# Reordered first-stage loads, x in three pieces, and ternary feed-forward weights staged and rounded inside the first seven pairs

**Profile.** How to read it: one execution, slowest core, us unless ns; L and a number is a source line. 1 busy time by engine, 2 the same in 40 slices (tenths; PEclk the granted TensorE clock), 3 DMA queues, 4 the chain that set the end, 5 groups by cost and what they waited for, 6 DMA issues and landing times.

```text
span 2757.3 us, 75626 instructions
## 1 busy us (share of the span) xinstructions
PE 2527.0 (92%) x32404; PEld 2173.4 (79%) x32404; DVE 1699.7 (62%) x3035; ACT 1377.3 (50%) x2201; POOL 837.3 (30%) x854
## 2 busy tenths in 40 slices
PE   6999885499999999999999999999999976999997
PEld 3566554388888888888888888888888854999997
DVE  3467778244575575665655755756666555777775
ACT  1233434255555555555555555556555532655653
POOL 1010003234434434344344344343443401111111
PEclk9999997799999999999999999999999976999999
DMA  8876745401101100110011001001100102666664
GB/s 338 313 305 266 285 167 183 148 26 38 38 29 38 42 25 30 42 38 29 30 38 41 30 27 52 26 29 42 38 29 29 64 2 64 224 207 209 208 202 144
DMA packets 61265, 283.47 MB, mean 103 GB/s; under 512 B 5137, under 2 KB 36242, under 8 KB 46354
## 3 DMA queue, kind: packets, MB, share of 16 engines
q1 hardware_dynamic: 52818, 268.73, 26.8%
q0 software_dynamic: 8160, 10.29, 2.3%
HBM read 247.45 MB, written 33.65 MB: 102 GB/s over the span
## 4 chain that ended last, share of the span: by engine, by line
PE 60%; DVE 13%; issue 10%; DMA 6%; POOL 5%; ACT 4%; SPq 1%; DVEq 0%; POOLq 0%; ACTq 0%
PE PS L1433 7%; PE PS L1269 6%; PE PS L1257 5%; DVE mpart L1803 3%; PE PS L1246 3%; PE PS L1244 3%; PE PS L1245 3%; PE PS L1178 3%; PE PS L1429 3%; PE PS L1512 2%; PE PS L1513 2%; POOL ctx_lo L599 2%; PE PS L1514 2%; DMA unit_raw<-in_experts 2%; DVE sideB L1792 2%
## 5 line engine op out<-in xcount | busy, mean ns | idle before, releaser
L1803 DVE TENSOR_REDUCE mpart<-PS 128x1 f32<-128x802 f32 (+1 forms) x512 | 484.9, 986 | 242.5 <-PE PS L1257 241.4
L915 ACT ACTIVATE probs<-PS 128x1024 f32<-128x1024 f32 (+1 forms) x416 | 413.4, 1025 | 214.4 <-PE PS L1433 214.4
L591 POOL TENSOR_TENSOR k_lo<-probs,k_hi 128x400 fp32r<-128x400 f32 (+1 forms) x256 | 250.3, 978 | 286.1 <-ACT k_hi L838 286.1
L599 POOL TENSOR_TENSOR ctx_lo<-ctx_raw,ctx_hi 128x801 fp32r<-128x801 f32 x128 | 223.5, 1757 | 367.6 <-ACT ctx_hi L850 359.0
L1433 PE MATMUL PS<-qbd_hi,k_hi 64*128 64x256 f32 (+1 forms) x1664 | 313.3, 373 | 0.0
L1257 PE MATMUL PS<-k_hi,qbd_hi 128*128 128x512 f32 (+2 forms) x1024 | 266.8, 363 | 29.8 <-POOL ctx_lo L599 15.5
L837 ACT COPY probs<-PS 128x400 f32<-128x400 f32 (+1 forms) x256 | 126.3, 493 | 272.4 <-PE PS L1237 221.1
L1244 PE MATMUL PS<-wkv_hi,ctx_hi 128*128 128x256 f32 (+1 forms) x832 | 236.5, 284 | 0.0
L1433 PE MATMUL PS<-qbd_lo,k_hi 64*128 64x256 f32 (+1 forms) x1664 | 234.3, 278 | 0.0
L1246 PE MATMUL PS<-wkv_hi,ctx_lo 128*128 128x256 f32 (+1 forms) x832 | 234.2, 281 | 0.0
L1433 PE MATMUL PS<-qbd_hi,k_lo 64*128 64x256 f32 (+1 forms) x1664 | 234.1, 278 | 0.0
(11 more groups left out here) (318 smaller groups left out, 6259.7 us busy)
## 6 DMA issues: line engine op xcount, KB each, us to landing
unit_raw<-in_experts SPq DMA_DIRECT2D x46, 1536.0 KB, 7.0
ctxN<-in_ctxN SPq DMA_DIRECT2D x16, 3328.0 KB, 11.0
ctxT<-in_ctxT SPq DMA_DIRECT2D x16, 3204.0 KB, 11.2
ctx_raw<-in_ctxT SPq DMA_DIRECT2D x64, 801.0 KB, 4.3
slots_d<-pad_rows SPq DMA_DIRECT2D x18, 1040.0 KB, 12.4
xg<-slots_d SPq DMA_DIRECT2D x23, 260.0 KB, 2.7
x<-in_x SPq DMA_DIRECT2D x1, 2048.0 KB, 10.2
sum_d<-x SPq DMA_DIRECT2D x1, 2048.0 KB, 14.2
```

Source lines behind the costliest of these rows:

```text
L599: g.tensor_tensor(ctx_lo[:, a, cols], ctx_raw[:, cols], ctx_hi[:, a, cols].bitcast(F32), ALU.subtract).then_inc(s.ctx_lo_ready, 1)
L915: act.activation(probs[rows, t % PROBS, :], PS[rows, 1024 * (t % 2):1024 * (t % 2) + 1024], ACT.Exp).then_inc(s.pr_ready, 1)
L1803: v.tensor_reduce(mpart[:, pair, half:half + 1], PS[:, at:at + width], AX, ALU.max).then_inc(s.mx_red, 1)
```

**Starting point.**

- median of 3 runs: 2762.62 us (2757.52 to 2762.82)
- the profiled execution, time and span: 2759.04 us, 2757.3 us
- granted TensorE clock, mean: 0.964
- TensorE busy; VectorE; ScalarE; GpSimd: 92%; 62%; 50%; 30% of the span
- 0 to 27 us: DMA share, GB/s: 0.90, 358
- 27 to 52 us: DMA share, GB/s: 0.75, 303
- 95 to 118 us: DMA share, GB/s: 0.84, 330
- 185 to 208 us: VectorE busy; DMA share, GB/s: 17.29 of 23 us; 0.75, 289

**Task.**

```python
def _L0_xattn_ref(q, y, Wq, Wk, Wv):              # y: the context, 32 x 1601 x 256
    k_proj = y @ Wk
    scores = (q @ Wq) @ k_proj^T / sqrt(256)
    return softmax(scores) @ (k_proj @ Wv)
def weight_quant(w):                              # ternary weights
    scale = 1.0 / jnp.clip(jnp.mean(jnp.abs(w)), 1e-05)
    return jnp.clip(jnp.round(w * scale), -1, 1) / scale
def _L0_ffn_ref(x, w1, conv_w, conv_b, w2):       # w1 1024 x 256, w2 256 x 1024
    h = silu(depthwise_conv1d(act_quant(x) @ weight_quant(w1).T) + conv_b)
    return act_quant(h) @ weight_quant(w2).T
x = x + _L0_xattn_ref(_layernorm(x), ctx, ...)
x = x + _L0_attn_ref(_layernorm(x), ...)          # causal, one head
x = x + _L0_ffn_ref(_layernorm(x), ...)
x = x + ...                                       # three more layers: attention with 16 heads to the context,
                                                  # 16-head causal attention, a mixture of 8 experts
```

**Change tried.** The three fold weights and the first two tiles of x are loaded first, on semaphores of their own. Then come both context buffers of pair 0, the few weights that the pairs use, four more tiles of x, and w1; w2, the last ten tiles of x and the weights of later stages are issued between the context loads of pairs 2 to 5. w1 and w2 are staged in two feed-forward buffers (`hidden_f`), the fold weights in the third. The product `vout` moves behind the first queries. VectorE sums w1 in pair 1 and w2 in pair 3, and rounds w1 in pair 4 and w2 in pair 6, each at a place behind `mask_s` and ahead of `ffn(2 * i)`. A small ScalarE copy is added ahead of the wait for the fold.

```diff
--- before.py
+++ after.py
@@ -356,7 +356,7 @@
             return gate, up, m[:, 2 * KT * UJ * P:UW].rearrange("p (j n) -> p j n", j=UJ)
 
         S_ = {n: sem(n) for n in """
-            first_in weights_in consts_ready ctxT_in ctxN_in ctxB_in wkv_in out_stored
+            first_in x_first x_more x_rest w1_in w2_in tern_read weights_in b_weights_in consts_ready ctxT_in ctxN_in ctxB_in wkv_in out_stored
             vec_step pool_step ln_var ln_rstd xn_ready xn_ps xnT_ready xs_ready xs_ps xsT_ready
             fold_ps fold_ready tern_sum tern_ps
             qk_ps qk_ready scores_ps nmax_ready probsA_ready pT_ps pT_ready av_ps att_ready attT_ps attT_ready outA_ps x_done
@@ -377,17 +377,16 @@
         NCONST = 22
 
 
-        raw = ctxNf
+        raw = hidden_f[2][:, :, :].rearrange("p t n -> p (t n)")
         wqT_raw, wkT_raw, wv_raw = (raw[:, 512 * n:512 * n + 512].rearrange("p (k n) -> p k n", k=KT) for n in range(3))
-        w1_raw = work[:, 0, 0:KT * HID]
-        w2_raw = work[:, 1, 0:HT * D]
-        first_loads = [
-            (wqT_raw, io["w_xqT"]), (wkT_raw, io["w_xkT"]), (wv_raw, io["w_xv"]),
-            (x[:, :, :], io["x"]), (w1_raw, io["w1T"]), (w2_raw, io["w2T"])]
-        loads = [(w[n][:, :, :], io["w_" + n]) for n in WEIGHTS] + [
-            (wo[:, :, :], io["w_o"]), (convw[:, :, :], io["conv_w"]), (convb[:, :], io["conv_b"])]
-        FIRST_IN = 16 * len(first_loads)
-        WEIGHTS_IN = 16 * len(loads)
+        w1_raw, w2_raw = (hidden_f[n][:, :, :].rearrange("p t n -> p (t n)") for n in range(2))
+        fold_loads = [(wqT_raw, io["w_xqT"]), (wkT_raw, io["w_xkT"]), (wv_raw, io["w_xv"])]
+        a_loads = [(w[n][:, :, :], io["w_" + n]) for n in A_WEIGHTS] + [(convw[:, :, :], io["conv_w"]), (convb[:, :], io["conv_b"])]
+        b_loads = [(w[n][:, :, :], io["w_" + n]) for n in WEIGHTS if n not in A_WEIGHTS] + [(wo[:, :, :], io["w_o"])]
+        X_FIRST, X_MORE = 2, 6
+        FIRST_IN = 16 * len(fold_loads)
+        A_WEIGHTS_IN = 16 * len(a_loads)
+        B_WEIGHTS_IN = 16 * len(b_loads)
         XDONE_A = 2 * TILES
         XDONE_F = XDONE_A + TILES
         XDONE_B = XDONE_F + 3 * TILES
@@ -395,24 +394,38 @@
 
         @block.sync
         def _(sp):
-            for dst, src in first_loads:
+            for dst, src in fold_loads:
                 sp.dma_start(dst, src).then_inc(s.first_in, 16)
+            sp.dma_start(x[:, 0:X_FIRST, :], io["x"][:, 0:X_FIRST, :]).then_inc(s.x_first, 16)
+
+            nkeys = ctxN[:, :, :, :].rearrange("p b t n -> p b (t n)")
 
             def pair_of(src, i):
                 return src[bass.ds(2 * i, 2), :, :].rearrange("b p n -> p b n")
 
-
-            sp.dma_start(ctxT[:, :, :], pair_of(io["ctxT"], 0)).then_inc(s.ctxT_in, 16)
-            for dst, src in loads:
-                sp.dma_start(dst, src).then_inc(s.weights_in, 16)
-            sp.wait_ge(s.fold_ps, 2)
-            nkeys = ctxN[:, :, :, :].rearrange("p b t n -> p b (t n)")
-            sp.dma_start(nkeys, pair_of(io["ctxN"], 0)).then_inc(s.ctxN_in, 16)
-            with sp.Fori(1, TILES) as i:
+            def load_pair(i):
                 sp.wait_ge(s.scores_ps, i)
                 sp.dma_start(ctxT[:, :, :], pair_of(io["ctxT"], i)).then_inc(s.ctxT_in, 16)
                 sp.wait_ge(s.av_ps, i)
                 sp.dma_start(nkeys, pair_of(io["ctxN"], i)).then_inc(s.ctxN_in, 16)
+
+            sp.dma_start(ctxT[:, :, :], pair_of(io["ctxT"], 0)).then_inc(s.ctxT_in, 16)
+            sp.dma_start(nkeys, pair_of(io["ctxN"], 0)).then_inc(s.ctxN_in, 16)
+            for dst, src in a_loads:
+                sp.dma_start(dst, src).then_inc(s.weights_in, 16)
+            sp.dma_start(x[:, X_FIRST:X_MORE, :], io["x"][:, X_FIRST:X_MORE, :]).then_inc(s.x_more, 16)
+            sp.dma_start(w1_raw, io["w1T"]).then_inc(s.w1_in, 16)
+            load_pair(1)
+            load_pair(2)
+            sp.dma_start(w2_raw, io["w2T"]).then_inc(s.w2_in, 16)
+            load_pair(3)
+            sp.dma_start(x[:, X_MORE:TILES, :], io["x"][:, X_MORE:TILES, :]).then_inc(s.x_rest, 16)
+            load_pair(4)
+            for dst, src in b_loads:
+                sp.dma_start(dst, src).then_inc(s.b_weights_in, 16)
+            with sp.Fori(5, TILES) as i:
+                load_pair(i)
+
             def load_ctx(n, a):
                 sp.wait_ge(s.ctx_lo_ready, (KT * n + a) * CTX_PARTS)
                 sp.dma_start(ctx_raw[:, :], io["ctxT"][n, :, a * NKP:(a + 1) * NKP]).then_inc(s.ctxB_in, 16)
@@ -739,11 +752,9 @@
                 act.copy(xnT[:, :, :].rearrange("p k t -> p (k t)"), bank(at, 256)).then_inc(s.xnT_ready, 1)
 
             act.wait_ge(s.consts_ready, NCONST)
+            act.copy(reload[:, :], eps[:, :])
             act.wait_ge(s.fold_ps, 1)
             act.copy(fold[:, :, :].rearrange("p k n -> p (k n)"), bank(0)).then_inc(s.fold_ready, 1)
-            act.wait_ge(s.fold_ps, 2)
-            act.copy(vout[:, :, :].rearrange("p k n -> p (k n)"), bank(1)).then_inc(s.fold_ready, 1)
-
             def copy_qkT():
                 act.wait_ge(s.qk_ps, T["qk_ps"].up())
                 act.copy(qkT[:, :, :].rearrange("p k t -> p (k t)"), bank(0, 256, at=256)).then_inc(s.qk_ready, 1)
@@ -821,6 +832,8 @@
 
             copy_xnT()
             copy_qkT()
+            act.wait_ge(s.fold_ps, 2)
+            act.copy(vout[:, :, :].rearrange("p k n -> p (k n)"), bank(1)).then_inc(s.fold_ready, 1)
             for i in range(TILES):
                 act_pair_a(i)
             def evac(piece, n):
@@ -1038,11 +1051,7 @@
                 for k in range(KT):
                     mm = pe.matmul(bank(0, D, at=o * D), wqT_raw[:, k, o * P:o * P + P], wkT_raw[:, k, :], start=k == 0, stop=k == KT - 1)
             mm.then_inc(s.fold_ps, 1)
-            for o in range(KT):
-                for k in range(KT):
-                    mm = pe.matmul(bank(1, D, at=o * D), wkT_raw[:, k, o * P:o * P + P], wv_raw[:, k, :], start=k == 0, stop=k == KT - 1)
-            mm.then_inc(s.fold_ps, 1)
-            pe.wait_ge(s.fold_ready, 2)
+            pe.wait_ge(s.fold_ready, 1)
 
             def transpose_xn(to=0):
                 pe.wait_ge(s.xn_ready, T["xn"].up())
@@ -1114,6 +1123,8 @@
                         hidden_group(GROUPS * f + m)
                 for f in chunk_at(step, 8):
                     pe.wait_ge(s.xf_ready, TPC * (f + 1))
+                    if f == 0:
+                        pe.wait_ge(s.tern_read, 2)
                     if f >= 2:
                         pe.wait_ge(s.diag_ready, TPC * (f - 1))
                     for a in range(KT):
@@ -1191,6 +1202,8 @@
                 if not first:
                     weigh_s()
                 ffn(2 * i + 1)
+                if first:
+                    pe.wait_ge(s.fold_ready, 2)
                 pe.wait_ge(s.attT_ready, T["attT"].up())
                 for k in range(KT):
                     mm = pe.matmul(bank(7, D), attT[:, k, :], vout[:, k, :], start=k == 0, stop=k == KT - 1)
@@ -1200,11 +1213,21 @@
             transpose_xn()
             queries_a()
 
+            for o in range(KT):
+                for k in range(KT):
+                    mm = pe.matmul(bank(1, D, at=o * D), wkT_raw[:, k, o * P:o * P + P], wv_raw[:, k, :], start=k == 0, stop=k == KT - 1)
+            mm.then_inc(s.fold_ps, 1)
+            pe_pair_a(0)
+            pe.wait_ge(s.weights_in, A_WEIGHTS_IN)
+            pe_pair_a(1)
             pe.wait_ge(s.tern_sum, 1)
-            pe.matmul(bank(2, 2), ones[:, :], small[:, 86:88], start=True, stop=True).then_inc(s.tern_ps, 1)
-            pe_pair_a(0)
-            pe.wait_ge(s.weights_in, WEIGHTS_IN)
-            for i in range(1, TILES):
+            pe.matmul(bank(3, 1), ones[:, :], small[:, 86:87], start=True, stop=True).then_inc(s.tern_ps, 1)
+            pe_pair_a(2)
+            pe_pair_a(3)
+            pe.wait_ge(s.tern_sum, 2)
+            pe.wait_ge(s.tern_read, 1)
+            pe.matmul(bank(3, 1), ones[:, :], small[:, 87:88], start=True, stop=True).then_inc(s.tern_ps, 1)
+            for i in range(4, TILES):
                 pe_pair_a(i)
             transpose_xs()
             project_s()
@@ -1453,6 +1476,7 @@
                 for n in range(2):
                     pe_batch(n, first, last, ranked)
 
+            pe.wait_ge(s.b_weights_in, B_WEIGHTS_IN)
             prepare(QUERY_AT[0])
             ffn(2 * TILES + 3)
             prepare(QUERY_AT[1])
@@ -1577,21 +1601,28 @@
                 v.wait_ge(s.ln_rstd, T["rstd"].up())
                 return v.tensor_scalar(xn, xi, mv[:, 0:1], rstd[:, 1:2], ALU.subtract, ALU.mult)
 
-            v.wait_ge(s.first_in, FIRST_IN)
+            v.wait_ge(s.x_first, 16)
             v.wait_ge(s.consts_ready, NCONST)
             layer_norm(x[:, 0, :]).then_inc(s.xn_ready, 1)
-            for n, r in enumerate((w1_raw, w2_raw)):
-                v.tensor_reduce(small[:, 86 + n:87 + n], r, AX, ALU.add, apply_absolute_value=True).then_inc(s.vec_step, 1)
```

(47 more changed lines are left out.)

**Predicted.** The prediction took the kernel as bound first by loads, then by a chain of dependent work. Gains of 12.6 us less losses of 4.2 us gave net 8.4 us and 2754 us, range 2746 to 2761.

**Outcome.** The kernel needs nearly the same time, 0.3% less.

| | before | after |
|---|---|---|
| median of 7 runs each, us | 2757.52 (2754.72 to 2762.82) | 2751.28 (2745.56 to 2754.45) |
| ratio of the times | | 0.997, 95% interval 0.9958 to 0.9982 |
| the profiled execution, time and span | 2759.04, 2757.3 | 2751.28, 2749.5 |
| granted TensorE clock, mean | 0.964 | 0.963 |

Faster by 0.30%, or 8.3 us of 2757.5 by the ratio (5.0 to 11.6 by its interval); the medians are 6.2 us apart, the profiled spans 7.8 us. (Four more runs of the kernel before, taken beside the kernel after, moved its median from 2762.62 to 2757.52.)

The account below looks back on a forecast made before the run.

Parts of the forecast that it names:

- The start: Start of pair 0: the last fold weight lands earlier, so TensorE begins near 7 us instead of 17.4, gaining 10.4 us.
- The rounding out of pair 0: Pair 0: the maximum no longer waits for rounding between the scores' end at 32.86 and 35.09 us, giving back 2.2 us.
- That an earlier start passes to the end: All pairs: each is a dependent chain of about 21 to 23 us, so an earlier start should reach the end.
- The moved loads: w2, ten tiles of x and later weights fit mostly between context loads (11.7 us of a pair's 21); 0.5 us lost.
- The strongest way to the other side: Pairs 1 to 5: moved loads push context past its need, 3 us each, ending near 2769 us; slower given chance 0.06.
- The rounding in pair 4: Pair 4: VectorE idles only 2.06 us, TensorE has about a microsecond of other work; some 0.7 us of rounding exposed.
- The rounding in pair 6: Pair 6: more feed-forward work than pair 5, whose VectorE idle time is already 0.98 us; about 3 us lost.
- Perhaps another microsecond if TensorE stays warm through pair 0: Pair 0: a possible extra gain of about a microsecond on top of the net 8.4 us, if TensorE stays warm.

**Why the prediction was right, and which of its steps missed.**

The main cause of the measured outcome: the chain of pairs (the 16 tiles of 128 tokens that stage A, the first three layers, goes through) starts 12.8 us sooner, and that start is passed on through the kernel. VectorE's rounding, moved into pairs 4 and 6, gives 4.4 us of it back, 1.3 of them by way of TensorE's clock. In pair 0 and in pairs 9 to 13 the two profiled executions differ by another 2.4 us where TensorE's granted clock differs; this part varies between executions and is not shown to be an effect of the change. At the last pair the lead over the kernel before, read at VectorE's maximum of the scores, is 5.8 us (0.2 us more went in small steps in pairs 1 to 3); the profiled spans are 7.8 us apart, the timed ratio of 0.997 is 8.3 us (5.0 to 11.6). Forecast were 8.4 us of gain and 2754 us; measured were 2751.28 us. The forecast counted from a median of 2762.62 us; from 2757.52 us, the median of seven runs, 8.4 us of gain give 2749.1.

- **The start, forecast at 10.4 us: right.** TensorE's first product began at 7.03 us instead of 17.42, ended by the landing of the last fold weight, and the scores of pair 0 at 16.62 instead of 27.25. The split wait alone does not give it. With the common wait split, and the loads in their old order, TensorE began at 7.37 us and then stood 3.23 us waiting for the sums of the feed-forward weights and 4.75 us for the context of pair 0, which lay behind 4 MB of x and feed-forward weights; its scores then took 8.55 us instead of 5.61, and it measured 0.999 (0.998 to 1.0) of the time before. In the kernel before, ScalarE's table load of 1.28 us stood at 21.29 us, behind TensorE's first product and beside the product `vout`; with the small copy that the change adds it comes at 0.81 us, ahead of both. What the start would be without that copy was not run.
- **The rounding out of pair 0, forecast at 2.2 us: right.** The maximum of pair 0 starts at 22.28 us, 0.06 us behind the end of the scores; before it was 2.23 us behind.
- **That an earlier start passes to the end: right, and shown.** With the start of the changed kernel put back by 15.7 us and all else kept, the last pair came 12.5 us later and the time rose by 14.9 us (1.0024 of the kernel before, against 0.997). Had the pairs been paced by their loads, the delay would have been swallowed. The pairs themselves are longer than the forecast took them: 21 to 23 us holds up to pair 8, and from there on they take 23 to 27 us in the kernel before.
- **The moved loads, forecast at 0.5 us: they cost nothing that shows.** A transfer of the transposed context took 13.1 us in the median of the first 130 us instead of 11.7, but no wait of any engine between 16 and 400 us ended with a transfer. The forecast misread the room: it set 11.7 us of context loads against a pair's 21, but a pair loads two buffers, and the other one takes 10.8 us more. What left room is that a transposed context is needed only some 15 us behind its issue (in the kernel before the scores of pair 2 end at 79.06 us, those of pair 3 start at 94.51). The strongest way to the other side, loads that push the context past its need, did not come about.
- **The rounding in pair 4, forecast at 0.7 us: right, 0.73 us** (lead 11.96 to 11.23). VectorE's three passes of 3.8 us stood against some 2 us of idle time and about 1 us in which TensorE had other work; TensorE waited 0.49 us.
- **The rounding in pair 6, forecast at 3 us: right in its mechanism, small by 0.7 us.** The lead fell by 3.69 us (11.24 to 7.55). TensorE waited 2.16 us for VectorE, and its granted clock in the 2.6 us behind that wait was 0.50. In the kernel whose start was put back, the wait was the same 2.16 us, the clock behind it 1.00, and the loss 2.39 us. So the wait costs 2.4 us, and the clock, if it falls, 1.3 more. With two of the three passes left out in both pairs, the lead stood at 13.79 us in pair 4 and in pair 7, and the time was 0.9937 (0.9921 to 0.9954) of the kernel before: the loss in these pairs is VectorE's passes.
- **"Perhaps another microsecond if TensorE stays warm through pair 0": the condition was not met, and 0.6 us was lost.** The granted clock was 0.50 through the transposes of pair 0 and for the first 3.1 us of the weighing, against 1.9 us before; the weighing took 7.37 us instead of 6.79, and 0.6 us of the lead went. TensorE's wait in front of the transposes had shrunk from 6.03 to 3.83 us, and the clock had fallen all the same. How soon it comes back varies: from these transposes to the next scores it was 13.54 us before and 14.18 after, but 12.88 with the start put back and 12.71 with two rounding passes left out, with the same instructions in pair 0 and the same wait of 3.83 us. In those two executions the microsecond was nearly there (0.7 and 0.8 us), so one profile does not settle its sign.
- **Not in the sum: pairs 9 to 13.** The lead fell by another 1.8 us there (7.54 to 5.78), 1.25 of it from pair 13 to pair 14. In pairs 9, 11 and 13 TensorE stands 2.7 us before the transposes of the scores, in both kernels. From these transposes to the next scores it took 13.99, 14.01 and 13.05 us before, 14.25, 14.25 and 14.30 after. In pairs 9 and 11 the clock fell in both kernels, in the kernel before later: its transposes ran at 0.79 and 0.90 (after: 0.59 and 0.58), but the first 3 us of its weighing at 0.71 and 0.60. In pair 13 the kernel before kept a clock of 1.00 through both. That pair is the exception: the three other kernels that were run (start put back, two rounding passes left out, only the wait split) took 13.99 to 14.48 us in each of these pairs. So most of this loss is a pair that went well in the one profile of the kernel before, and not shown to come from the change. Why the clock stayed up there is open.

So the forecast of 2754 us was good in part by cancelling: stage A gave 5.8 us by the traces, 2.6 us less than forecast. Where the granted clock was lower than in the kernel before 3.7 us went (0.6 in pair 0, 1.3 in pair 6, 1.8 in pairs 9 to 13), and the other terms came out 1.1 us better than forecast. The rest of the kernel was 2.0 us shorter in the profiled execution after (2351.7 us from the last scaled rows of stage A, at 403.57 us before and 397.78 after, to the end; 2353.7 before). The change moves no work there, and the same stretch took 2351.7, 2353.2 and 2355.1 us in those three other kernels. The difference of 2 us between stage A and the spans lies within that scatter, and cannot be put down to the change.

The Trainium skill says of TensorE, in "TensorE: Matmul & The Clock Gate", section "The HAM clock gate (the "warmup" mystery)": "the default state is throttled, and activity releases the throttle." The traces of pair 0 agree: 0.50 at the transposes behind the wait, 0.99 in the later part of the weighing. The same section of the Trainium skill has it that the point at which the clock rises shifts from run to run, and pair 0 is a case of that: behind the same wait the clock of the changed kernel was still 0.50 for the first 3.1 us of the weighing, and with two rounding passes left out later on it had a mean of 0.91 over the first 0.8 us of it. The Trainium skill gives 500 ns either way for that shift; here it was close to 3 us.

**What to carry to other kernels.**

Order the first loads by the first use of their bytes, and give each use its own semaphore: the split alone gained 1.3 us at the first maximum, split and order together (with the rounding moved) 12.8; the order alone was not run. Work that is moved off the start must go where its engine has room: 3.8 us of VectorE fitted pair 4, with 2 us of idle time, at a price of 0.7 us, and pair 6, with none in front of the scaling, at a price of 3.7 (2.4 where the clock stayed up). For a change of this size, read the same instruction in several traces, since the untouched rest of this kernel alone scatters by 3 us, and one pair by more than 1 us with the clock.

**What the runs showed of the hardware.**

A wait costs more than its length when it lowers TensorE's clock: 32 score products that took 5.61 us at full clock took 8.55 us behind idle times of 3.23 and 4.75 us with 0.59 us of work between, and stood at a granted clock of 0.50 for the first 5.85 us. Whether a wait does so is not fixed by its length: behind 2.16 us, with the same instructions around it, the clock was 0.50 in one kernel and 1.00 in another. Behind waits of 2.7 us in three pairs of five kernels it fell in 14 cases of 15, in the transposes or in the weighing behind them, and stayed at 1.00 in one.
